# Cross-attention and product-key expert layer: a new opening on TensorE, 36 candidate sums instead of 64, three subtractions moved to VectorE, one normalisation moved to ScalarE

**Profile.** One profiled execution on the slowest core, in us unless ns is written; L12 is line 12 of the kernel. 1 busy time (PEld: TensorE's weight loads), 2 busy tenths in 40 slices (PEclk: granted clock), 3 DMA queues, 4 the chain that ended last, 5 costly groups with the idle time before them and its releaser, 6 DMA issues.

```text
span 1158.3 us, 38461 instructions
## 1 busy us (share of the span) xinstructions
PE 1116.5 (96%) x15946; PEld 915.5 (79%) x15946; DVE 1036.9 (90%) x3977; ACT 736.2 (64%) x1273; POOL 22.2 (2%) x25
## 2 busy tenths in 40 slices
PE   6788899999999999999999999999999999998998
PEld 4665678878788888878788887878888887876887
DVE  3787999999999999999999999999999999998833
ACT  2277666666666676666676676576666666664654
POOL 7000000000000000000000000000000000000000
PEclk9599899999999999999999999999999999998999
DMA  9300000000000010101000000000000000000000
GB/s 332 126 2 20 11 11 3 29 3 29 3 20 12 3 29 3 29 3 29 3 20 12 2 29 3 29 2 23 9 20 12 2 20 3 10 3 10 3 11 10
DMA packets 18462, 26.96 MB, mean 23 GB/s; under 512 B 1008, under 2 KB 17264, under 8 KB 17264
## 3 DMA queue, kind: packets, MB, share of 16 engines
q1 hardware_dynamic: 18288, 24.51, 6.5%
HBM read 20.32 MB, written 4.19 MB: 21 GB/s over the span
## 4 chain that ended last, share of the span: by engine, by line
PE 84%; DVE 10%; ACT 2%; issue 2%; POOL 1%; DMA 1%; SPq 0%; DVEq 0%; ACTq 0%; POOLq 0%
PE bank L1068 27%; PE bank L1049 18%; PE bank L1051 9%; PE bank L1102 9%; PE bank L1193 7%; PE bank L1074 2%; PE bank L1177 2%; PE bank L1148 2%; PE bank L1165 2%; PE bank L1129 2%; DVE top_at L717 2%; PE bank L1155 2%; DVE hot_a L811 1%; PE bank L1021 1%; PE bank L989 1%
## 5 line engine op out<-in xcount | busy, mean ns | idle before, releaser
L1068 PE MATMUL bank<-z,down_t 128*128 128x256 f16 x3072 | 380.9, 274 | 1.4 <-DVE w_lo L840 0.9
L1049 PE MATMUL bank<-up,w_hi 128*128 128x256 f16 x2048 | 350.3, 273 | 6.5 <-DVEq L862 5.4
L1068 PEld LDWEIGHTS bank<-z,down_t 128*128 128x128 f16 x3072 | 296.5, 98 | 53.6 <-ACT w_lo L449 3.9
L458 ACT ACTIVATE bank<-bank,gelu_scale 128x512 f32<-128x512 f32 x256 | 169.5, 662 | 197.6 <-PE bank L1068 189.9
L1051 PE MATMUL bank<-up,w_lo 128*128 128x256 f16 x1024 | 279.7, 273 | 0.0
L1049 PEld LDWEIGHTS bank<-up,w_hi 128*128 128x128 f16 x2048 | 199.2, 98 | 48.8 <-issue 12.1
L495 ACT ACTIVATE s_all<-bank,s_scale 128x512 f32<-128x512 f32 x256 | 161.8, 684 | 84.8 <-PE bank L1102 84.8
L832 DVE TENSOR_TENSOR bank<-bank,s_all 128x512 f32<-128x512 f32 x256 | 177.7, 694 | 13.1 <-ACT bank L458 6.9
L442 ACT ACTIVATE w_hi<-bank 128x512 f16<-128x512 f32 x256 | 153.2, 598 | 50.2 <-DVE bank L832 50.0
L811 DVE TENSOR_TENSOR hot_a<-codes_t,col 128x2048 f16<-128x2048 f16 x128 | 155.5, 1214 | 3.0 <-PE bank L1102 2.5
L1102 PEld LDWEIGHTS bank<-hot_b,hot_a 64*128 64x128 f16 x8192 | 111.0, 93 | 32.8 <-issue 28.1
(11 more groups left out here) (134 smaller groups left out, 1098.8 us busy)
## 6 DMA issues: line engine op xcount, KB each, us to landing
x_in<-in_x SPq DMA_DIRECT2D x16, 256.0 KB, 2.8
q_t<-in_ctx SPq DMA_DIRECT2D x16, 256.0 KB, 3.0
s_all<-in_L_ffn_expert_down SPq DMA_DIRECT2D x4, 1024.0 KB, 10.7
s_all<-in_L_ffn_expert_up SPq DMA_DIRECT2D x4, 1024.0 KB, 13.8
out_dram<-x SPq DMA_DIRECT2D x16, 256.0 KB, 2.2
up<-in_L_ffn_w_q SPq DMA_DIRECT2D x1, 2048.0 KB, 12.6
up<-in_L_ffn_keys SPq DMA_DIRECT2D x2, 256.0 KB, 13.6
up<-in_L_xattn_w_q SPq DMA_DIRECT2D x1, 256.0 KB, 2.7
```

The costliest lines, as they stand in the source:

```text
L458: nc.scalar.activation(tile, tile, ACT.Gelu, scale=gelu_scale[:, 0:1]).then_inc(gelu_ready, 1)
L1049: mm(acc[t], w_hi[:, (n - UP_LAG) % WBUF, e, cols], up[:, 2 * j + e, part, :], start=(j == 0 and e == 0 and t == 0 and part == 0), stop=Fa ...
L1068: h = mm(h_ps[n % HBUF][:, e * NTOK : (e + 1) * NTOK], down_t[:, gp, a, j * P : (j + 1) * P], z16[:, (it + 1) % 3, zp, a, :], start=(e == ...
```

**Starting point.**

| what | value |
|---|---|
| median of 3 runs | 1153.95 us |
| the profiled execution: own time / span | 1160.08 us / 1158.3 us |
| busy: TensorE, VectorE, ScalarE | 1116.5 us (96%), 1036.9 us (90%), 736.2 us (64%) |
| first dense matmul in the chain | 149.4 us |
| one pass in the steady part, from a product of line 1155 to the next pass's | 400.69 to 466.14 us |
| L1049, two matmuls of 256 columns, in the chain of the steady part | 0.22 us |
| L729, the 64 sums of 16 heads (128x1024) | 1.22 us each, once a pass |
| L735 MAX8 and L743 FIND_INDEX8 over 64 sums | 0.21 and 0.22 us, 16 each a pass |
| L590 on x_in, normalising the next batch (128x256) | 0.41 us, 2 a pass |

**Task.**

```python
x = x + xattn(_layernorm(x), ctx, ctx, w_q, w_k, w_v, causal)      # softmax(q k^T / 16) v
def ffn(x, w_q, keys, expert_down, expert_up, norm_w):
    xn = _rmsnorm(x, norm_w)
    q = (xn @ w_q.T).reshape(b, t, H, 2, DK)
    s1, i1 = top_k(q[..., 0, :] . keys[:, :, 0, :], 8)
    s2, i2 = top_k(q[..., 1, :] . keys[:, :, 1, :], 8)
    all_sc = s1[..., :, None] + s2[..., None, :]                   # 8 x 8 sums
    fs, pk = top_k(all_sc, 8)
    fi = i1 * 64 + i2 at pk
    hidden = gelu(xn . expert_down[fi]) * relu(fs)
    return sum over heads and picks of hidden * expert_up[fi]
x = x + ffn(_layernorm(x), ...)
```

**Modification.** Four things. The opening: eight dummy matmuls on zeros run ahead of the first load's arrival and more between the steps of passes 0 and 1; the first down chunk and `wv` are loaded first; the key products are handed over in four parts; the largest values of the down matrix and its scales are taken in slots 5 and 6 instead of 7; down blocks are turned in slots 7, 8, 11 and 13; up blocks are split a slot earlier from slot 4 on; the last one-hot groups of pass 1 come a slot earlier. Of the 64 sums only 36 are formed, all of the best row's eight and the first four of the seven others, and the rank pair is decoded from the new numbering with four small operations instead of two. In slots 6, 8 and 10 the low half is subtracted by VectorE, without the matmul and without ScalarE. The next batch's tokens are normalised by ScalarE with an offset that VectorE computes.

```diff
     UP_LAG = 3
-    UP_AT = {0: (0, 2), 1: (2, 4), 5: (4, 6), 6: (6, 8), 7: (8, 10), 8: (10, 12), 9: (12, 14), 10: (14, 16)}
+    UP_AT = {0: (0, 2), 1: (2, 4), 4: (4, 6), 5: (6, 8), 6: (8, 10), 7: (10, 12), 8: (12, 14), 9: (14, 16)}
     TURNED = 6
-    DOWN_AT = {8: (0, 1), 11: (1, 4), 13: (4, 8)}
+    DOWN_AT = {7: (0, 2), 8: (2, 3), 11: (3, 4), 13: (4, 8)}
     HOT_AT = (6, 8, 9, 10, 11, 12, 13, 14)
+    HOT_FIRST = (6, 8, 9, 10, 11, 12, 12, 13)
     HBUF = 3
     LOW_LAG = 2
+    LOW_LEFT = (0, 2, 4, 12, 14)
...
-        sums = work.bitcast(F32).rearrange("p (t h a) -> p t h a", t=NT, h=NHEAD)
+        sums = work.bitcast(F32)[:, 0 : NT * NHEAD * NSUM].rearrange("p (t h a) -> p t h a", t=NT, h=NHEAD)
...
+        def low_left(n):
+
+            return (n + LOW_LAG) % NPAIR in LOW_LEFT
+
+        def lows(n, left):
+
+            whole, rest = (n + LOW_LAG + 1) // NPAIR, (n + LOW_LAG + 1) % NPAIR
+            made = whole * len(LOW_LEFT) + sum(1 for k in LOW_LEFT if k < rest) - sum(1 for k in LOW_LEFT if k < LOW_LAG)
+            return made if left else n + 1 - made
...
-            for i in range(NCHUNK):
+            expert_piece(down_in, expert_down, down_loaded, 0)
+            weight(wv[:], halves(attn_wv), wv_loaded)
+            for i in range(1, NCHUNK):
...
+            def x_normalise(b):
+                act.wait_ge(x_root_ready, b + 1)
+                act.wait_ge(x_loaded[b % 2], 16 * (b // 2 + 1))
+                after(act, front_filled, (b - 1) * FILLS + 8)
+                for t in range(NT):
+                    nc.scalar.activation(normed[:, t, :], x_in[:, b % 2, t, :], ACT.Identity, bias=offset[:, t : t + 1],
+                                         scale=rstd[:, NT + t : NT + t + 1]).then_inc(normed_ready, 1)
...
-                    if lagged(stages, k, LOW_LAG) and n % 2 == 0:
+                    if lagged(stages, k, LOW_LAG) and k in LOW_LEFT:
                         low_part(n - LOW_LAG)
...
+                    if "following" in stages and k == 10:
+                        x_normalise(it + 1)
...
-                            act.wait_ge(keys_made, 1)
                             for a in range(ND):
                                 for s in range(2):
+                                    act.wait_ge(keys_made, 2 * a + s + 1)
...
-            def keys():
-
-                down_largest(3)
+            def keys_largest():
+
                 dve.wait_ge(keys_raw_ready, 2 * ND)
                 nc.vector.tensor_reduce(key_max, flat(keys_raw), X, ALU.max,
                                         apply_absolute_value=True).then_inc(key_max_ready, 1)
-                down_scales()
...
+            def keys():
...
                 dve.wait_ge(keys_hi_ready, 1)
                 nc.vector.scalar_tensor_tensor(keys_q[:, 1], keys_raw, key_scale, keys_q[:, 0], ALU.mult,
                                                ALU.subtract).then_inc(keys_q_ready, 1)
+                z_low(0, 0)
+                up_largest(1)
+
+            def z_low(b, it):
+
+                dve.wait_ge(copied, copy_no(b, "z_hi"))
+                after(dve, h_filled, (it - 2) * NPAIR)
+                nc.vector.scalar_tensor_tensor(
+                    flat(z16[:, b % 3, 1]), f_ps[1][:], Z_SCALE, flat(z16[:, b % 3, 0]), ALU.mult,
+                    ALU.subtract).then_inc(z_lo_ready, 1)
...
+            def x_offset(steps):
+
+                steps.link(nc.vector.scalar_tensor_tensor(offset[:], mean_var[:, NT:, 0], -1.0, rstd[:, NT:],
+                                                          ALU.mult, ALU.mult))
+                dve.sem_inc(x_root_ready, 1)
...
-                pairs = [P, NT * NHEAD, K, K]
                 side = lambda s: top[:, s].rearrange("p t h k -> p (t h) k")
+                every = sums.rearrange("p t h a -> p (t h) a")
+                pick.add(nc.vector.tensor_tensor(
+                    every[:, :, 0:K], side(0)[:, :, 0:1].to_broadcast([P, NT * NHEAD, K]), side(1), ALU.add))
+                pairs = [P, NT * NHEAD, K - 1, K // 2]
                 pick.link(nc.vector.tensor_tensor(
-                    sums.rearrange("p t h (a b) -> p (t h) a b", a=K), side(0).unsqueeze(3).to_broadcast(pairs),
-                    side(1).unsqueeze(2).to_broadcast(pairs), ALU.add))
+                    every[:, :, K:].rearrange("p g (a b) -> p g a b", b=K // 2),
+                    side(0)[:, :, 1:].unsqueeze(3).to_broadcast(pairs),
+                    side(1)[:, :, 0 : K // 2].unsqueeze(2).to_broadcast(pairs), ALU.add))
...
-                pick.add(ts(rank[:, 0], at, 3, None, ALU.logical_shift_right))
-                pick.add(ts(rank[:, 1], at, K - 1, None, ALU.bitwise_and))
+                row, rows = quarter[:, 0], quarter[:, 1]
+                pick.link(ts(row, at, 2, None, ALU.logical_shift_right))
+                pick.add(ts(rank[:, 0], row, -1.0, 0.0, ALU.add, ALU.max))
+                pick.link(nc.vector.scalar_tensor_tensor(rows, row, 2.0, row, ALU.is_ge, ALU.mult))
+                pick.add(nc.vector.scalar_tensor_tensor(rank[:, 1], rows, -4.0, at, ALU.mult, ALU.add))
...
-                    if lagged(stages, k, LOW_LAG) and k % 2:
+                    if lagged(stages, k, LOW_LAG) and k not in LOW_LEFT:
...
-                    if "pick" in stages and k in HOT_AT:
-                        one_hot(HOT_AT.index(k), it - 1, hot)
+                    if "pick" in stages:
+                        for g in hot_groups(it, k):
+                            one_hot(g, it - 1, hot)
                     if "front" in stages:
-                        if k == 9:
-                            dve.wait_ge(copied, copy_no(b, "z_hi"))
-                            after(dve, h_filled, (it - 2) * NPAIR)
-                            nc.vector.scalar_tensor_tensor(
-                                flat(z16[:, it % 3, 1]), f_ps[1][:], Z_SCALE, flat(z16[:, it % 3, 0]), ALU.mult,
-                                ALU.subtract).then_inc(z_lo_ready, 1)
-                    if "following" in stages and k == 10:
-                        x_normalise(it + 1)
+                        if it > 0 and k == 9:
+                            z_low(b, it)
...
-                        if it == 0 and k == 9:
-                            up_largest(1)
-                            up_largest(2)
...
+                    if it == 0 and k == 5:
+                        x_moments(1, front)
+                        down_largest(3)
+                    if it == 0 and k == 6:
+                        down_scales()
+                        keys_largest()
+                    if it == 0 and k == 13:
+                        up_largest(2)
                         up_largest(3)
-                    if it == 0 and k == 14:
+                    if it == 0 and k == 15:
                         up_scales()
...
+            def stay_busy(count, into, of=blank):
+
+                for _ in range(count):
+                    mm(into[:], of[:, 0:P], of[:, 0:BANK], start=True, stop=True)
+
+            pe.wait_ge(blank_ready, 1)
+            stay_busy(8, bank[3])
...
+            stay_busy(4, bank[3])
             pe.wait_ge(attn_t_ready, 2)
             for a in range(ND):
                 for c in range(ND):
                     t = mm(bank[2][:, a * D : (a + 1) * D], attn_t[:, 0, c, a * P : (a + 1) * P], attn_t[:, 1, c, :],
                            start=(c == 0), stop=(c == ND - 1))
             t.then_inc(wqk_made, 1)
-            pe.wait_ge(wqk_ready, 1)
...
+                if k < 2:
+                    stay_busy(3, bank[0])
...
+                    stay_busy(3, bank[0])
+                if k == 4:
+                    stay_busy(5, bank[0])
...
-                    t.then_inc(keys_made, 1)
+                            t.then_inc(keys_made, 1)
...
             def turn_down(g):
 
                 if g == 0:
                     pe.wait_ge(down_scale_ready, 1)
+                if g == ND:
                     pe.wait_ge(keys_raw_ready, 2 * ND)
...
+                            if it == 1 and k > max(UP_AT) + 1:
+                                if k == max(UP_AT) + 2:
+                                    pe.wait_ge(up_lo_ready, NPAIR)
+                                stay_busy(4, bank[1], down_t[:, 0, 0])
...
+                    if "pick" in stages and k == TURN_AT:
+                        if it == 1:
+                            pe.wait_ge(down_lo_ready, NE * ND // 4)
+                        turn_picks(it - 1)
```

More of the change, by code:

```diff
@@ L47, in cross_attention_and_expert_ffn @@
     NPICK = NHEAD * K
+    NSUM = K + (K - 1) * K // 2
     NEXP = NKEY * NKEY
@@ L76, in cross_attention_and_expert_ffn @@
     EXPONENT = 0x7F800000
-    C_SEARCH, C_PICK, C_HOT, C_FINAL = 64, 53, 16, 2
+    C_SEARCH, C_PICK, C_HOT, C_FINAL = 64, 56, 16, 2
     es = ExitStack()
@@ L123, in cross_attention_and_expert_ffn @@
         newton = sb("newton", [P, 2 * NT])
+        offset = sb("offset", [P, NT])
         neg_max = sb("neg_max", [P, NT])
@@ L153, in cross_attention_and_expert_ffn @@
```

(81 more changed lines are left out.)

**Forecast.** TensorE was taken to bound the steady part, with VectorE becoming or sharing the bound after the change. From 1153.95 us, 11 us for the opening and 4 us for the steady part came off, giving 1139 us; range 1129 to 1148 us.

**Effect.** The kernel now needs 3.8% more time.

The changed kernel takes 1197.62 us (median of 4 runs, 1196.46 to 1198.23) against 1153.85 us before (median of 4 runs beside it): a ratio of 1.0376, 95% interval 1.0364 to 1.0389, so 3.8% slower, 43.8 us.

The account below looks back on a forecast made before the run.

Parts of the forecast that it names:

- 11 us from the opening: Opening: key products at full clock, down blocks filling TensorE's idle time, and smaller gains save 11 us.
- 4 us from the steady part: Steady part: perhaps 0.25 us a pass is gained, 4 us over 16 passes.
- TensorE bounds the steady part: Steady part before the change: TensorE is the bound, busy 598.91 of 600 us, VectorE close behind at 576.46 us.
- VectorE gets 0.7 us a pass more: Steady pass: VectorE's added less removed work nets some 0.7 us, about its spare time; it becomes or shares the bound.
- of TensorE's 0.65 us a pass, 0.25 us is left: Steady pass: three matmuls fewer save TensorE 0.65 us, of which perhaps 0.25 us remains as gain.
- the scans of 36 sums: VectorE's 32 scans a pass: if they shrink with 28 fewer elements, about 0.9 us less.
- the 64 sums: VectorE's forming of the sums in a steady pass: about 0.4 us less.
- each moved subtraction: Low halves of slots 6, 8 and 10 on VectorE: 0.68 us each, 2.05 us a pass in all.
- The rival that it named: Scans do not shrink, VectorE over 1 us a pass above TensorE, opening clock low: about 1162 us; chance of slower 0.04.
- key products at half clock: Opening: key products run 13.56 us mostly at 1.2 GHz; keeping TensorE busy should halve this, 6.8 us less.
- The changed order of the down blocks: Opening: down scales no longer wait and down blocks fill TensorE's idle time, some 3 to 5 us more.

**Why the prediction was wrong, and what made the kernel slower.**

**The forecast.** It said 1139 us, faster: 11 us from the opening and 4 us from the steady part. The kernel takes 1197.6 us against 1153.9 us before. The kernels told of below were measured against 1154.0 us for the one before.

**The main cause.** Moving the low half of slot 6 to VectorE costs the time. Given back alone, with all the rest of the change kept, the kernel takes 1153.4 us, 44 us less; moved alone in the kernel before, it costs 26 us (1180.1 against 1154.0 us). Most of that is what the subtraction waits for. In slot 5 ScalarE copies the turned picks and then writes the high half of the tile; in slot 6 VectorE needs that high half first. It stood 2.43 us with nothing to do, just ahead of its 6 us of slot 6, and the low half that TensorE needs for slot 8 comes after those 6 us. TensorE then waited 2.55 us. As long as ScalarE made that low half, the wait for the high half stood in TensorE's and ScalarE's queues, and VectorE passed straight on.

The stall costs its full length because VectorE has no time to spare. With slots 8 and 10 moved and slot 6 given back, the chain that ended last already runs through VectorE from pass to pass, 65.4 us each. The subtraction in slot 6 adds 0.6 us to that, from its start to the start of the next instruction, which makes 66.0 us, and the stall comes on top:

| kernel | stall in slot 6 | sum | measured pass |
|---|---|---|---|
| the changed kernel | 2.4 us | 68.4 us | 68.4 us |
| the picks turned as early as before | 1.5 us | 67.5 us | 67.5 us |
| ScalarE writes the high half ahead of the copies | 0.7 us | 66.7 us | 66.7 us |

So of 3.0 us a pass, 2.4 us are the stall and 0.6 us the subtraction itself. The granted clock adds a little: after the wait of 2.55 us it was 0.66 for 4.2 us, but only three of thirteen such waits had this behind them, for 0.7 us each. With all slots given back VectorE stands 1.3 us a pass for a high half as well, at another place, and it costs nothing: there the chain runs through TensorE, and the pass is 65.4 us.

The Trainium skill says in "PSUM — Partial Sum Buffer", section "Engine vs sequencer instructions", that the queues of ScalarE, VectorE and GpSimd are strict FIFO. The traces agree: VectorE's residual sums were not started in the 2.43 us, though the attention's product that they read had ended at 422.57 us, 1.8 us before the high half, and exchanging two neighbours in ScalarE's queue, with no work changed, took the kernel from 1197.6 to 1170.5 us.

**The second part of it.** The change also turns the picks 1.3 us later, behind the attention's product of slot 5 on TensorE. Everything behind the turning moves with it: the copies, the high half, VectorE's stall. With the turning put back the kernel takes 1180.9 us, so 17 of the 44 us hang on it. But they hang on it only through slot 6: with slot 6 given back and the turning left late, the pass is 65.4 us. Neither the prediction nor the list of the changes speaks of the turning; it stands in the diff alone (`TURN_AT`).

**Step by step.**

1. TensorE bounds the steady part before the change, and VectorE is close behind. Right: 598.91 and 576.46 us busy in 600 us.
2. VectorE gets 0.7 us a pass more, about what it had spare, and becomes the bound or shares it; of TensorE's 0.65 us a pass, 0.25 us is left. Right that VectorE becomes the bound, and its load was sized well: it is busy 63.4 us a pass after the change and 62.9 us before. The gain was too hopeful even so. With only slots 8 and 10 moved, VectorE is the bound, and the pass is 65.4 us, no shorter. The terms: the scans of 36 sums take 0.18 and 0.19 us instead of 0.21 and 0.22 us; the 64 sums at 1.22 us became two additions of 0.28 and 0.62 us.
3. The step that failed: each moved subtraction was priced at its 0.68 us of work, and the wait that it brings into VectorE's queue was put at nothing. Such waits before the change were even counted as time to spare. In slot 6 the wait is 2.4 us a pass, more than three times the work, and it falls on the engine that the prediction itself expected to become the bound. The rival that it named, VectorE over 1 us a pass above TensorE in work, is not what happened, but VectorE is the bound. The trace of before shows the wait. VectorE ended slot 5 (the first of the two multiplications from 412.67 us on) at 413.36 us, and ScalarE ended that high half at 414.89 us; VectorE's low half for slot 8 was ready at 420.38 us, and TensorE started the product of slot 8 at 420.88 us:

```profile
412.67 1.47 DVE L832 TENSOR_TENSOR bank<-bank,s_all 128x512 f32<-128x512 f32 x2
...
414.28 0.61 ACT L442 ACTIVATE w_hi<-bank 128x512 f16<-128x512 f32 x1
...
419.70 0.68 DVE L840 TENSOR_TENSOR w_lo<-bank,w_hi 128x512 f16<-128x512 f32 x1
...
420.88 1.47 PE L1068 MATMUL bank<-z,down_t 128*128 128x256 f16 x12
```

   That is a stall of 1.5 us ahead of a slack of 0.5 us. With slot 6 alone moved in the kernel before, the stall was 1.49 us and the pass 1.8 us longer: stall and subtraction together are 2.1 us, so by this sum VectorE had about 0.3 us a pass to spare and not 0.7 us.
4. The opening gives 11 us. Wrong as well. With every slot given back the kernel takes 1154.5 us, so opening, sums and normalisation give nothing that shows (the ratio lies between 0.9994 and 1.0019). Two things went wrong.
   - 6.8 us were for key products at half clock. That was one execution. Profiled again, the same kernel ran them in 7.31 us instead of 13.56 us, with a pass 0 of 63.0 us instead of 69.2 us. The first profiled execution took 1160.08 us against a median of 1153.95 us, and those 6 us were this; the timed runs of this kernel lie between 1152.0 and 1156.1 us, so the gain was taken from time that they don't spend.
   - The changed order of the down blocks brought less than the 3 to 5 us: pass 0 takes 59.5 to 63.9 us in the five profiles with the new opening, where the second profile of before has 63.0 us. And pass 1 is longer, 56.7 instead of 52.5 us. There TensorE waits 2.65 us for a low half of the up matrix which ScalarE writes behind the copies of the same late picks, and its next four matmuls take 3.5 us instead of 1.98 us. With the turning put back this wait is gone, but pass 1 still takes 55.4 us; where the other 3 us come from stays open.

The timeline of pass 1 with all slots given back, TensorE, then ScalarE:

```profile
90.69 3.51 PE L1090 MATMUL bank<-s_all,w_hi 128*128 128x512 f32 x4 [2.65 <-ACT up L600]
```

```profile
88.08 0.60 ACT L514 ACTIVATE codes_t<-bank 128x512 f16<-128x512 f16 x1 [3.07 <-PE bank L1111]
88.58 0.59 ACT L517 ACTIVATE weights_t<-bank 128x512 f16<-128x512 f16 x1
89.05 1.10 ACT L596 ACTIVATE up<-bank 128x512 f16<-128x512 f32 x2
90.01 1.12 ACT L600 ACTIVATE up<-bank 128x512 f16<-128x512 f32 x2
```

ScalarE stood 3.07 us for the turned picks while the halves of the up matrix queued behind them: the same pattern as in slot 6, on another engine. With the turning put back this idle time is 0.79 us. (Before the change ScalarE stood 2.79 us at this place too.)

**What stays open.** What the dummy matmuls give by themselves was not tried. In the five profiles of kernels that have them the key products took 7.33 us with the granted clock of 28 to 36 us at 1.00; of the three profiles without them two had 0.50 there. That is too few to say that they keep the clock up. Slots 8 and 10 bring nothing with VectorE's work as it is ordered; whether another order would let them was not tried either.

**What to carry to other kernels.**

When an instruction moves to another engine, ask first what it waits for, when that arrives, and what stands behind it in the new queue; only then add up busy times. Two copies of 0.6 us ahead of the high half, instead of behind it, cost 27 us here, because they lengthened a stall from 0.7 to 2.4 us in each of some 15 passes, on the engine that set the pass. Only there did a stall cost its full length; with VectorE not the bound, one of 1.3 us a pass cost nothing. And before a gain is taken from a profile's opening, compare the profiled execution with the timed ones: 6 us too much in it can be the very 6 us that the change is meant to save.

**What the runs showed of the hardware.**

The granted clock in the opening is not a property of the program. The kernel before, unchanged, ran its 64 key products once at 0.50 (13.56 us) and once at 0.95 (7.31 us). From 28 to 36 us TensorE was busy without a gap in both (us, then busy time and instructions of TensorE's two queues, VectorE, ScalarE and GpSimd; the third figure from the end is the clock):

```profile
28.00:36.00 8.00, 8.00 (x38) 7.84 (x37) 6.30 (x26) 0.00 (x0) 0.95 (x1) 0.50 1.01 417
```

```profile
28.00:36.00 8.00, 8.00 (x70) 7.85 (x68) 6.54 (x26) 0.22 (x1) 0.71 (x1) 0.95 1.01 414
```

In the first, the clock was 0.50 over the whole of 28 to 52 us. The kernel with slot 6 alone moved, whose opening is that of before, was profiled at 0.50 over the same stretch. The Trainium skill says in "TensorE: Matmul & The Clock Gate", section "Part 1: The HAM clock gate", that the low clock is the default and that activity releases it, at a point which varies from run to run. The profiles agree that it varies; in two of three, 8 us of busy TensorE did not release it.

In the steady part TensorE waited 2.54 to 2.90 us in slot 8 of thirteen passes, each time after a stretch with the clock at 1.00. Behind three of these waits the clock of the next 4.2 us was 0.66, 0.59 and 0.62; behind ten it was 1.00. So a wait of this size is charged again, in part, in some passes and not in others: the three passes were 0.7 us longer. With only the turning put back, where the waits were 1.9 us at the longest, the granted clock of 400 to 1000 us was 1.00, against 0.99 after the change.
